# Attention block on one core: a fourth place for split tiles, a third for exponentials, the output tile evacuated in mid-pair, and x, residual and store DMAs issued by ACT

## The chip, the cores and the metric

The kernel runs on one core of one Trainium2 chip. The metric is the device time of one execution in microseconds (us); the time of a kernel is the median of its runs. TensorE is PE, VectorE is DVE, ScalarE is ACT, GpSimd is POOL and SyncE is SP, which here only issues DMAs. The engines run their own instruction streams and meet at semaphores.

## What is computed

Sixteen images of 512 channels and 32 x 32 places go through group normalisation, a projection to queries, keys and values, attention with 8 heads over the 1024 places, an output projection and a residual sum, all in float32.

```python
xn = group_norm(x, gn_gamma, gn_beta)                 # 32 groups
qkv = einsum('oc,bchw->bohw', qkv_w, xn) + qkv_b
q, k, v = split(qkv, 3, axis=1)                       # 8 heads of 64 channels, t = s = 1024
attn = softmax(einsum('bhdt,bhds->bhts', q, k) * hd ** -0.5, axis=-1)
h = einsum('bhts,bhds->bhdt', attn, v).reshape(b, c, h, w)
out = x + einsum('oc,bchw->bohw', proj_w, h) + proj_b
```

## The kernel before

Every matmul operand is kept as two parts, a high one and a low one, and a product is the sum of three matmuls (high x high, high x low, low x high), so that narrow types give float32 accuracy.

The unit of work is a **step**: one head and one tile of 128 query rows, 64 steps (`STEPS`) to an image. A step k (K counts over all images) goes through these stages: PE writes its 128 x 1024 scores into one of three PSUM slots (`pair_scores`, L879, two steps at a time, `scores[:, k % RING]` with `RING` = 3); DVE takes the row maximum (`row_max`, L457); ACT takes the exponential into `prob` and sums it (`exp`, L729); DVE forms the reciprocal (`recip`, L462 and L465); the high half of the normalised row goes to the tile `ps`, by ACT for even steps (`high_even`, L735) and by POOL for odd ones (`high_odd`, L675); DVE writes the low half (`low`, L469); SP issues a transposing DMA from `ps` to `pt` (L571); and after four steps (a unit) PE multiplies `pt` with the values (`prob_v`, L893), ACT and DVE evacuate the 128 x 256 result as `on_hi` (`out_high`, L740) and `on_lo` (`out_low`, L476).

The steps are done in pairs, p = 0 to 31 in an image, k = 2p. In the iteration p each engine does its part of the steps K+1, K+2 and K+3, in the order in which `batch(b)` writes it. Beside each pair runs one **chunk** of other matmul work (`slot(b, p)`): 128 x 512 of the queries and keys, of the values of this or the next image, or of the output projection of the image before (PROJ: p = 12 to 15 and 20 to 23). PE computes it into `mix` (L863, L851), ACT evacuates it to `fl` (`evacuate`, L722), and POOL splits it into its two parts or, for PROJ, adds the residual in `hs` (L655 to L668), one iteration later. The statistics of the next image's x run on DVE from p = 3 to 16, its normalisation on ACT from p = 17 to 23 (L796 and the high half `xn_hi`, L803) and on POOL from p = 20 to 23 (the low half `xn_lo`, L644).

Three kinds of buffer hold the pipeline. `ps` has three places, and step k uses `k % 3`; `staged_free` is the wait for the transposing DMA that last read the place. An image has 64 steps and 64 is not a multiple of three, so that the first step of the next image shares its place with step 63, the step just before it. `prob` has two places, one for even and one for odd steps, and `exp` of step k waits until `low` of step k-2 is done. `on_hi` and `on_lo` have a place for each image of a pair of images.

SP is one queue in program order: at the start of an image the 2 MB load of the next x (L532), and among the transposing DMAs the two residual loads at p = 9 and at p = 18 and one at p = 14, 15, 22 and 23 (L543), and the stores at p = 13 to 16 and 21 to 24 (L547, each after POOL has added the residual, `s_split`). A transposing DMA waits for its `low` and for the half of `pt` that it overwrites (`s_pv`). Image 0 and image 15 are written out; images 1 to 14 are a loop with a branch at its end, on every engine.

```python
            else:
                prev = (STEPS - 1, STEPS - 3, STEPS - 2)[k]
                unit = UNITS * b + prev // 4 - UNITS
            engine.wait_ge(s_pt[prev % 4], 16 * (unit + 1))
```

## Time and profile before

| | us |
|---|---|
| median of 3 runs | 3957.12 |
| lowest, highest | 3944.55, 3962.36 |
| the profiled execution, its own time | 3961.7 |
| span of the profiled execution | 3959.9 |
| DVE busy | 3245.8 (82%) |
| PE busy | 3161.6 (80%) |
| ACT busy | 2361.3 (60%) |
| POOL busy | 1560.2 (39%) |
| DMA queue of the data | 87.9% of 16 engines |

The span is that of the instructions; the time has 1.8 us around it. Busy is the time in which an engine executes; a wait at a semaphore isn't busy. The DMA share counts the time from a packet's start to its end, so that packets that wait for each other count too. The granted clock of PE was 0.941 of full speed on average. Each row of the trace gives a start in the span and a duration; the idle time of the engine just before stands in brackets with what ended it. A row of a stretch gives its bounds, its length, and the busy time (and instructions) of PE, its weight loads, DVE, ACT and POOL, then PE's granted clock, the DMA share and GB/s.

### The profile page before, as it was taken

What the parts mean: (1) busy time and instruction counts of PE and PEld (TensorE: products, weight loads), DVE (VectorE), ACT (ScalarE), POOL (GpSimd) and SP (SyncE); (2) the same over time, 40 slices, a digit from 0 to 9 for tenths busy, and PEclk for the clock granted to TensorE, in tenths of its full rate; (3) what the DMA queues carried; (4) which work ended last, traced back from release to release, by engine and by line L of the source; (5) the groups of instructions that cost most, each with busy time, mean ns of one, the idle gap of its engine ahead of it and who ended that gap; (6) DMA issues with size and microseconds to landing.
All of it is one profiled execution on the core that took longest, in us unless ns stands there. A gap on an engine that the chain in (4) does not pass through costs nothing.

```text
span 3959.9 us, 78374 instructions
## 1 busy us (share of the span) xinstructions
PE 3161.6 (80%) x26216; PEld 1997.3 (50%) x26216; DVE 3245.8 (82%) x5073; ACT 2361.3 (60%) x3513; POOL 1560.2 (39%) x1483
## 2 busy tenths in 40 slices
PE   4778888887888877888788787887888788787886
PEld 3545455554555545555454454544555455554653
DVE  7888879878797887978879788887988879788884
ACT  4665655656556565666656566565565655656663
POOL 2333343433334333344433434334343333434442
PEclk9999999999999999999999999999999999999998
DMA  2989899898998989989899898988989899998997
GB/s 71 175 149 170 165 165 168 161 167 165 166 161 165 167 167 165 170 157 178 164 166 172 166 164 166 168 169 169 166 163 171 168 161 165 165 170 168 157 192 151
DMA packets 2180403, 648.53 MB, mean 164 GB/s; under 512 B 2136640, under 2 KB 2136640, under 8 KB 2179904
## 3 DMA queue, kind: packets, MB, share of 16 engines
q1 hardware_dynamic: 2179904, 642.41, 87.9%
q8 instruction: 248, 4.06, 0.5%
q14 instruction: 251, 2.06, 0.2%
HBM read 71.84 MB, written 33.55 MB: 27 GB/s over the span
## 4 chain that ended last, share of the span: by engine, by line
DVE 28%; issue 24%; DMA 16%; ACT 13%; PE 11%; POOL 4%; SPq 3%; DVEq 0%; ACTq 0%; POOLq 0%
DMA pt<-ps 16%; DVE ps L469 10%; DVE small L457 9%; ACT prob L729 7%; ACT ps L735 5%; PE mix L863 3%; PE acc L893 3%; PE scores L879 3%; SPq L571 2%; DVE part L462 2%; POOL ps L675 2%; DVE rcp L465 2%; PE mix L851 1%; POOL hs L668 1%; DVE xstat L362 1%
## 5 line engine op out<-in xcount | busy, mean ns | idle before, releaser
L729 ACT ACTIVATE prob<-scores,small 128x1024 f32<-128x1024 f32 x1024 | 1138.6, 1112 | 1017.6 <-DVE small L457 852.6
L469 DVE SCALAR_TENSOR_TENSOR ps<-prob,rcp,ps 128x1024 f16<-128x1024 f32 x1024 | 1383.0, 1361 | 356.7 <-ACT ps L735 239.0
L675 POOL TENSOR_SCALAR ps<-prob,rcp 128x1024 f16<-128x1024 f32 x512 | 572.3, 1118 | 1974.9 <-DVE rcp L465 1677.3
L457 DVE TENSOR_REDUCE small<-scores 128x1 f32<-128x1024 f32 x1024 | 1202.1, 1215 | 101.6 <-PE scores L879 53.2
L893 PE MATMUL acc<-pt,v_hi 128*64 128x256 f16 x8192 | 785.2, 292 | 433.7 <-DVE on_lo L476 405.5
L735 ACT ACTIVATE ps<-prob,rcp 128x1024 f16<-128x1024 f32 x512 | 588.4, 1149 | 470.7 <-DMA pt<-ps 290.5
L893 PEld LDWEIGHTS acc<-pt,v_hi 128*64 128x64 f16 x8192 | 471.2, 116 | 633.8 <-issue 505.2
L893 PE MATMUL acc<-pt,v_lo 128*64 128x256 f16 x4096 | 627.9, 291 | 0.0
L879 PE MATMUL scores<-k_hi,q_hi 64*128 64x512 f32 x2048 | 469.5, 455 | 173.4 <-ACT prob L729 125.6
L879 PE MATMUL scores<-k_hi,q_lo 64*128 64x512 f32 x2048 | 415.5, 401 | 0.0
L722 ACT ACTIVATE fl<-mix,bias,inv 128x512 f32<-128x512 f32 x505 | 389.7, 772 | 43.0 <-PE mix L863 40.4
L879 PE MATMUL scores<-k_lo,q_hi 64*128 64x512 f32 x2048 | 413.7, 400 | 0.0
L879 PEld LDWEIGHTS scores<-k_hi,q_hi 64*128 64x128 f32 x2048 | 196.5, 188 | 396.6 <-issue 200.8
L863 PE MATMUL mix<-xn_hi,wt_hi 128*128 128x512 f16 x1016 | 284.4, 406 | 67.7 <-POOL xn_lo L644 37.2
L893 PEld LDWEIGHTS acc<-pt,v_lo 128*64 128x64 f16 x4096 | 273.1, 118 | 2.5
L863 PE MATMUL mix<-xn_lo,wt_hi 128*128 128x512 f16 x1016 | 273.0, 393 | 0.0
L863 PE MATMUL mix<-xn_hi,wt_lo 128*128 128x512 f16 x1016 | 267.3, 386 | 0.0
L644 POOL TENSOR_TENSOR xn_lo<-xs,xn_hi 128x1024 f16<-128x1024 f32 x64 | 137.9, 2155 | 287.5 <-ACT xn_hi L803 259.4
L462 DVE TENSOR_SCALAR part<-sums 128x1 f32<-128x1 f32 x1024 | 156.5, 153 | 113.7 <-ACT prob L729 17.6
L879 PEld LDWEIGHTS scores<-k_hi,q_lo 64*128 64x128 f32 x2048 | 198.8, 190 | 47.3
L879 PEld LDWEIGHTS scores<-k_lo,q_hi 64*128 64x128 f32 x2048 | 199.8, 191 | 23.5
L729 ACT ACTIVATION_READ_ACCUMULATOR prob<-scores,small 128x1 f32 x1024 | 197.9, 193 | 0.0
(108 smaller groups left out, 3430.5 us busy)
## 6 DMA issues: line engine op xcount, KB each, us to landing
xs<-in_x SPq DMA_DIRECT2D x16, 2048.0 KB, 8.2
hs<-in_x SPq DMA_DIRECT2D x128, 256.0 KB, 3.2
out<-hs SPq DMA_DIRECT2D x128, 256.0 KB, 2.3
pt<-ps SPq DMA_TRANSPOSE x1024, 4.5
pt<-in_L_conv_qkv_w SPq DMA_DIRECT2D x12, 256.0 KB, 2.6
pt<-in_L_conv_proj_w SPq DMA_DIRECT2D x4, 256.0 KB, 2.5
pt<-in_L_conv_gn_gamma SPq DMA_DIRECT2D x1, 256.0 KB, 3.7
pt<-in_L_conv_gn_beta SPq DMA_DIRECT2D x1, 256.0 KB, 4.5
```

The source lines that it names most:

```text
L457: dve.tensor_reduce(nmax[:, k % 4:k % 4 + 1], scores[:, k % RING, :], AX.X, ALU.max, negate=True).then_inc(s_max, 1)
L462: dve.tensor_scalar(part[:, k % 4:k % 4 + 1], sums[:, k % 4:k % 4 + 1], 1.0 / P_SCALE, None, ALU.mult).then_inc(s_part, 1)
L465: dve.reciprocal(rcp[:, k % 4:k % 4 + 1], part[:, k % 4:k % 4 + 1]).then_inc(s_rcp, 1)
L469: dve.scalar_tensor_tensor(out=ps[:, k % RING, 1, :], in0=prob[:, k % 2, :], scalar=rcp[:, k % 4:k % 4 + 1], in1=ps[:, k % RING, 0, :], op ...
L644: pool.tensor_tensor(xn_lo[:, c, :], xs[:, c, :], xn_hi[:, c, :], ALU.subtract).then_inc(s_xlo, 1)
L675: pool.tensor_scalar(ps[:, k % RING, 0, :], prob[:, 1, :], rcp[:, k % 4:k % 4 + 1], 1.0, ALU.mult, ALU.mult).then_inc(s_ph_odd, 1)
L722: act.activation(flat, mix[:] if bank is None else bank, ACT.Identity, scale=inv[:, t:t + 1], bias=bias[:, t:t + 1]).then_inc(s_ev, 1)
L729: act.activation(prob[:, k % 2, :], scores[:, k % RING, :], ACT.Exp, bias=nmax[:, k % 4:k % 4 + 1], scale=1.0, accum_out=sums[:, k % 4:k % ...
L735: act.activation(ps[:, k % RING, 0, :], prob[:, 0, :], ACT.Copy, scale=rcp[:, k % 4:k % 4 + 1]).then_inc(s_ph_even, 1)
L863: mm = pe.matmul(bank, WTT[w][:, c, t * P:(t + 1) * P], rhs, start=(e == 0), stop=(e == 11))
L879: mm = pe.matmul(scores[:, (k + head) % STEPS % RING, cols], qq[rows, p % 2, tile_], kk[rows, p % 2, cols], start=(n == 0), stop=(n == len ...
L893: mm = pe.matmul(acc[head * HD:(head + 1) * HD, 0, :], v[:, s, d:d + HD], pt[:, u % 2, head, part, s, :], start=(s == 0 and n == 0), stop= ...
```

## The change

`ps` gets a fourth place, indexed by `k % 4`, so that a step waits for the transposing DMA of the step four before it, over the border of two images too. `prob` gets a third place; `exp` of step k waits for `low` of step k-3 (k-2 for steps 1 and 63). The room comes from `on_hi` and `on_lo`, whose channel groups 2 and 3 are now shared by both images of a pair. In the iterations with an output tile, ACT evacuates its high half before `high_even` and DVE its low half between the two `low`. The loads of x (now at the end of iteration 0, not at the start of the image), the residual loads and the stores inside the images are issued by ACT, after the chunk's evacuation, with their waits. In batch 15's tail SP still issues them.

```diff
@@ -74,7 +74,7 @@
-        ps = sb("ps", [P, RING, 2, T], F16)
+        ps = sb("ps", [P, 4, 2, T], F16)
...
@@ -84,9 +84,9 @@
-        prob = sb("prob", [P, 2, T], F32)
-        on_hi = sb("on_hi", [P, 2 * CB * T], F16)
-        on_lo = sb("on_lo", [P, 2 * CB * T], F16)
+        prob = sb("prob", [P, RING, T], F32)
+        on_hi = sb("on_hi", [P, 6 * T], F16)
+        on_lo = sb("on_lo", [P, 6 * T], F16)
...
@@ -230,18 +230,26 @@
         def staged_free(engine, b, k):
-            first = isinstance(b, int) and b == 0
-            if k >= RING:
-                prev, unit = k - RING, UNITS * b + (k - RING) // 4
-            elif first:
+            if isinstance(b, int) and b == 0 and k < 4:
                 return
-            else:
-                prev = (STEPS - 1, STEPS - 3, STEPS - 2)[k]
-                unit = UNITS * b + prev // 4 - UNITS
-            engine.wait_ge(s_pt[prev % 4], 16 * (unit + 1))
+            engine.wait_ge(s_pt[k % 4], 16 * (UNITS * b + k // 4))
+
+        def prob_slot(k):
+
+            return 1 if k == STEPS - 1 else k % RING
+
+        def prob_user(k):
+
+            return {0: 4, 1: 2, STEPS - 1: 2}.get(k, RING)
+
+        def on_part(par, c, at, size):
+
+            if c < 2:
+                return bass.ds(par * (2 * T) + (c * T + at), size)
+            return slice((2 + c) * T + at, (2 + c) * T + at + size)
         def out_place(par, u):
-            return bass.ds(par * (CB * T) + (u // 4 * T + u % 4 * QT), QT)
+            return on_part(par, u // 4, u % 4 * QT, QT)
         def unit_at(b, p):
...
@@ -466,8 +474,8 @@
-                dve.scalar_tensor_tensor(out=ps[:, k % RING, 1, :], in0=prob[:, k % 2, :], scalar=rcp[:, k % 4:k % 4 + 1],
-                                         in1=ps[:, k % RING, 0, :], op0=ALU.mult,
+                dve.scalar_tensor_tensor(out=ps[:, k % 4, 1, :], in0=prob[:, prob_slot(k), :], scalar=rcp[:, k % 4:k % 4 + 1],
+                                         in1=ps[:, k % 4, 0, :], op0=ALU.mult,
...
@@ -496,13 +504,13 @@
                         row_max(K + 3, (k + 3) % STEPS)
                         recip(K + 2, (k + 2) % STEPS)
                     low(K + 1, k + 1, HALF_STEPS * b + k // 2 + 1)
+                    if p % 2 == 0 and not (first and p < 4):
+                        unit, u = unit_at(b, p - 1)
+                        out_low(unit, parity(b if p >= 4 else b + 1), u)
                     if more:
                         dve.wait_ge(s_rcp, K + 3)
                         low(K + 2, (k + 2) % STEPS, HALF_STEPS * b + k // 2 + 2)
                         recip(K + 3, (k + 3) % STEPS)
-                    if p % 2 == 0 and not (first and p < 4):
-                        unit, u = unit_at(b, p - 1)
-                        out_low(unit, parity(b if p >= 4 else b + 1), u)
                     if norm:
                         if 3 <= p < 11:
                             norm.stats(p - 3)
...
@@ -525,35 +533,31 @@
+        def load_x(engine, b):
+            hold(engine)
+            engine.dma_start(xs[:], xv[b]).then_inc(s_x_in, 16)
+        def chunk_view(dram, b, r8):
+            ot, h = r8 % 4, r8 // 4
+            return dram[b, :, ot, h * HALF:(h + 1) * HALF]
+        def load_residual(engine, b, r8):
+            hold(engine)
+            engine.dma_start(hs[:, r8 % 2, :], chunk_view(xv, b, r8)).then_inc(s_res[r8 % 2], 16)
+        def store(engine, b, r8):
+            hold(engine)
+            engine.dma_start(chunk_view(ov, b, r8), hs[:, r8 % 2, :]).then_inc(s_out[r8 % 2], 16)
+                    load_x(sp, 0)
...
@@ -568,34 +572,14 @@
-                sp.dma_start_transpose(out=dst, in_=ps[:, k % RING].rearrange("p l t -> p (l t)")).then_inc(s_pt[k % 4], 16)
+                sp.dma_start_transpose(out=dst, in_=ps[:, k % 4].rearrange("p l t -> p (l t)")).then_inc(s_pt[k % 4], 16)
-                if not last:
-                    sp.wait_ge(s_xlo, CB * (b + 1))
-                    load_x(b + 1)
-                    if not first:
-                        if p in (9, 18):
-                            for r in range(2):
-                                if p == 18:
-                                    sp.wait_ge(s_out[r], 16 * (4 * (b - 1) + 2))
-                                load_residual(b - 1, (p // 18) * 4 + r)
-                        if p == 27:
-                            for r in range(2):
-                                sp.wait_ge(s_out[r], 16 * 4 * b)
-                                hold(sp)
-                        if p >= 2 and slot(b, p - 2)[0] == PROJ and slot(b, p - 2)[2] % 4 < 2:
-                            what = slot(b, p - 2)[2]
-                            sp.wait_ge(s_out[what % 2], 16 * (4 * (b - 1) + what // 2 + 1))
-                            load_residual(b - 1, what + 2)
-                        if p >= 1 and slot(b, p - 1)[0] == PROJ:
-                            sp.wait_ge(s_split, number(b, p - 1) + 1)
-                            store(b - 1, slot(b, p - 1)[2])
...
@@ -672,7 +656,7 @@
-                pool.tensor_scalar(ps[:, k % RING, 0, :], prob[:, 1, :], rcp[:, k % 4:k % 4 + 1], 1.0,
+                pool.tensor_scalar(ps[:, k % 4, 0, :], prob[:, prob_slot(k), :], rcp[:, k % 4:k % 4 + 1], 1.0,
...
@@ -725,14 +709,14 @@
-                    act.wait_ge(s_pl, K - 1)
-                act.activation(prob[:, k % 2, :], scores[:, k % RING, :], ACT.Exp, bias=nmax[:, k % 4:k % 4 + 1],
+                    act.wait_ge(s_pl, K - prob_user(k) + 1)
+                act.activation(prob[:, prob_slot(k), :], scores[:, k % RING, :], ACT.Exp, bias=nmax[:, k % 4:k % 4 + 1],
-                act.activation(ps[:, k % RING, 0, :], prob[:, 0, :], ACT.Copy,
+                act.activation(ps[:, k % 4, 0, :], prob[:, prob_slot(k), :], ACT.Copy,
...
@@ -776,12 +760,12 @@
                     K, p = STEPS * b + k, k // 2
                     more = not (last and k >= STEPS - 2)
                     if more:
-                        exp(K + 2, (k + 2) % STEPS)
-                        high_even(b + (k + 2) // STEPS, (k + 2) % STEPS)
+                        exp(K + 2, (k + 2) % STEPS, not (first and k == 0))
                     if p % 2 == 0 and not (first and p < 4):
                         unit, u = unit_at(b, p - 1)
                         out_high(unit, parity(b if p >= 4 else b + 1), u)
                     if more:
+                        high_even(b + (k + 2) // STEPS, (k + 2) % STEPS)
                         exp(K + 3, (k + 3) % STEPS)
                     if active(b, p):
                         kind, db, what = slot(b, p)
...
@@ -789,6 +773,26 @@
+                    if not first:
+                        if p in (9, 18):
+                            for r in range(2):
+                                if p == 18:
+                                    act.wait_ge(s_out[r], 16 * (4 * (b - 1) + 2))
+                                load_residual(act, b - 1, (p // 18) * 4 + r)
+                        if p == 27:
+                            for r in range(2):
+                                act.wait_ge(s_out[r], 16 * 4 * b)
+                                hold(act)
+                        if p >= 2 and slot(b, p - 2)[0] == PROJ and slot(b, p - 2)[2] % 4 < 2:
+                            what = slot(b, p - 2)[2]
+                            act.wait_ge(s_out[what % 2], 16 * (4 * (b - 1) + what // 2 + 1))
+                            load_residual(act, b - 1, what + 2)
+                        if p >= 1 and slot(b, p - 1)[0] == PROJ:
+                            act.wait_ge(s_split, number(b, p - 1) + 1)
+                            store(act, b - 1, slot(b, p - 1)[2])
+                    if not last and p == 0:
+                        act.wait_ge(s_xlo, CB * (b + 1))
+                        load_x(act, b + 1)
...
```

The instructions of DVE in an iteration with an output tile (image 0, with the statistics of the next x), before:

```order
L457 TENSOR_REDUCE small<-scores 128x1 [waits s_scores] x2
L462 TENSOR_SCALAR part<-sums 128x1 [waits s_exp]
L465 RECIPROCAL rcp<-part 128x1 [waits s_part]
L469 SCALAR_TENSOR_TENSOR ps<-prob,rcp,ps 128x1024 [waits s_ph_odd]
L469 SCALAR_TENSOR_TENSOR ps<-prob,rcp,ps 128x1024 [waits s_ph_even,s_rcp]
L462 TENSOR_SCALAR part<-sums 128x1 [waits s_exp]
L465 RECIPROCAL rcp<-part 128x1 [waits s_part]
L476 SCALAR_TENSOR_TENSOR on_lo<-acc,on_hi 128x256 [waits s_onh]
```

The same iteration on DVE, now:

```order
L465 TENSOR_REDUCE small<-scores 128x1 [waits s_scores] x2
L470 TENSOR_SCALAR part<-sums 128x1 [waits s_exp]
L473 RECIPROCAL rcp<-part 128x1 [waits s_part]
L477 SCALAR_TENSOR_TENSOR ps<-prob,rcp,ps 128x1024 [waits s_ph_odd]
L484 SCALAR_TENSOR_TENSOR on_lo<-acc,on_hi 128x256 [waits s_onh]
L477 SCALAR_TENSOR_TENSOR ps<-prob,rcp,ps 128x1024 [waits s_ph_even,s_rcp]
L470 TENSOR_SCALAR part<-sums 128x1 [waits s_exp]
L473 RECIPROCAL rcp<-part 128x1 [waits s_part]
```

The low half of the output tile has moved ahead of one `low` and one reciprocal. The instructions of ACT in iteration 22 of an image in the loop, before:

```order
L729 ACTIVATE prob,sums<-scores,small 128x1024 [waits s_pl,s_max]
L735 ACTIVATE ps<-prob,rcp 128x1024 [waits s_rcp,s_pt3]
L740 ISA [waits s_pv]
L740 ACTIVATE on_hi<-acc 128x256
L726 REGISTER_ALU
L729 ACTIVATE prob,sums<-scores,small 128x1024 [waits s_pl,s_max]
L720 REGISTER_ALU [waits s_split]
L722 ACTIVATE fl<-mix,bias,inv 128x512 [waits s_chunk]
L802 REGISTER_ALU
L803 ACTIVATE xn_hi<-xs 128x1024 [waits s_xap]
```

The same iteration on ACT, now:

```order
L713 ACTIVATE prob,sums<-scores,small 128x1024 [waits s_pl,s_max]
L724 ACTIVATE on_hi<-acc 128x256 [waits s_pv]
L719 ACTIVATE ps<-prob,rcp 128x1024 [waits s_rcp,s_pt2]
L710 REGISTER_ALU
L713 ACTIVATE prob,sums<-scores,small 128x1024 [waits s_pl,s_max]
L704 REGISTER_ALU [waits s_split]
L706 ACTIVATE fl<-mix,bias,inv 128x512 [waits s_chunk]
L788 ISA
L546 ISA [waits s_out0]
L546 DMA hs<-in_x 128x512
L550 DMA out<-hs 128x512 [waits s_split]
```

The evacuation of the output tile stands ahead of `ps`, the wait of `ps` is for another semaphore of the transposing DMAs, and a residual load and a store stand behind the chunk's evacuation, each with a wait of its own.

## Rows read from the trace of the kernel before

**Rows 1.** The page's first part: busy time of each engine, share, instructions.
```profile
PE 3161.6 (80%) x26216; PEld 1997.3 (50%) x26216; DVE 3245.8 (82%) x5073; ACT 2361.3 (60%) x3513; POOL 1560.2 (39%) x1483
```

**Rows 2.** Waits: engine, line, waited for: us in total, times, longest.
```profile
ACT ps L735 <- DMA pt<-ps: 290.5, 135, 7.0
DVE ps L469 <- ACT ps L735: 239.0, 141, 6.7
DVE ps L469 <- POOL ps L675: 97.3, 61, 1.9
ACT prob L729 <- DVE ps L469: 155.4, 73, 3.0
PE acc L893 <- DVE on_lo L476: 405.5, 207, 4.7
```

**Rows 3.** Timeline at one border of two images: start, duration, engine, idle before.
```profile
2250.22 2.36 DVE L457 TENSOR_REDUCE small<-scores 128x1 f32<-128x1024 f32 x2 [0.89 <-PE scores L879]
...
2251.48 1.11 ACT L729 ACTIVATE prob<-scores,small 128x1024 f32<-128x1024 f32 x1 [2.35 <-DVE small L457]
...
2252.99 1.27 DVE L469 SCALAR_TENSOR_TENSOR ps<-prob,rcp,ps 128x1024 f16<-128x1024 f32 x1
...
2257.82 0.49 PE L879 MATMUL scores<-k_hi,q_hi 64*128 64x512 f32 x2 [3.48 <-issue]
...
2259.38 1.15 ACT L735 ACTIVATE ps<-prob,rcp 128x1024 f16<-128x1024 f32 x1 [6.69 <-DMA pt<-ps]
...
2260.02 0.64 PE L893 MATMUL acc<-pt,v_hi 128*64 128x256 f16 x4
...
2260.56 1.28 DVE L469 SCALAR_TENSOR_TENSOR ps<-prob,rcp,ps 128x1024 f16<-128x1024 f32 x1 [6.30 <-ACT ps L735]
...
2265.64 2.36 DVE L457 TENSOR_REDUCE small<-scores 128x1 f32<-128x1024 f32 x2 [3.54 <-issue]
```

**Rows 4.** Timeline of the next two iterations, behind the load of x.
```profile
2266.29 0.41 SPq L532 DMA_DIRECT2D xs<-in_x  x1
...
2272.92 0.64 PE L893 MATMUL acc<-pt,v_hi 128*64 128x256 f16 x4 [2.26 <-DVE on_lo L476]
...
2277.81 1.15 ACT L735 ACTIVATE ps<-prob,rcp 128x1024 f16<-128x1024 f32 x1 [2.87 <-DMA pt<-ps]
...
2279.59 0.40 PE L879 MATMUL scores<-k_hi,q_lo 64*128 64x512 f32 x2
```

**Rows 5.** Timeline of iteration 22 of an image: ACT, DVE and POOL.
```profile
2186.04 1.11 ACT L729 ACTIVATE prob<-scores,small 128x1024 f32<-128x1024 f32 x1
2186.15 2.13 POOL L644 TENSOR_TENSOR xn_lo<-xs,xn_hi 128x1024 f16<-128x1024 f32 x1 [4.07 <-ACT xn_hi L803]
...
2188.27 1.11 POOL L675 TENSOR_SCALAR ps<-prob,rcp 128x1024 f16<-128x1024 f32 x1
...
2189.41 3.47 DVE L469 SCALAR_TENSOR_TENSOR ps<-prob,rcp,ps 128x1024 f16<-128x1024 f32 x2 [1.78 <-POOL ps L675]
...
2191.78 1.11 ACT L729 ACTIVATE prob<-scores,small 128x1024 f32<-128x1024 f32 x1 [2.64 <-DVE ps L469]
...
2193.55 1.05 ACT L803 ACTIVATE xn_hi<-xs 128x1024 f16<-128x1024 f32 x1
2193.77 2.35 DVE L457 TENSOR_REDUCE small<-scores 128x1 f32<-128x1024 f32 x2
...
2195.02 1.11 ACT L729 ACTIVATE prob<-scores,small 128x1024 f32<-128x1024 f32 x1 [0.42 <-DVE small L457]
```

**Rows 6.** Busy time in two stretches of four iterations: 4 to 7, 21 to 24.
```profile
2060.20:2086.50 26.30, 23.05 (x231) 17.03 (x229) 24.48 (x39) 17.13 (x26) 11.50 (x13) 1.00 0.99 160
2175.60:2210.50 34.90, 24.52 (x192) 14.59 (x192) 26.05 (x35) 21.83 (x31) 17.83 (x12) 0.95 0.76 164
```
**Rows 7.** SP's issue of the residual loads: ns min/median/max.
```profile
L543 SPq DMA_DIRECT2D hs<-in_x x128: 327/502/1510, 390.1 to 3952.9; - x128
```

**Rows 8.** SP's issue of the transposing DMAs: ns min/median/max.
```profile
L571 SPq DMA_TRANSPOSE pt<-ps x1024: 1316/1989/6831, 97.1 to 3916.0; - x171
```

More of the change, by code:

```diff
@@ L555, in _ @@
                 if n == 2:
-                    load_x(0)
+                    load_x(sp, 0)
                 if n >= WRING:
@@ L612, in _ @@
                         sp.wait_ge(s_out[i], 16 * 4 * (B - 1))
-                        load_residual(B - 1, i)
+                        load_residual(sp, B - 1, i)
                 sp.wait_ge(s_split, NCH * (B - 1) + 24 + r + 1)
-                store(B - 1, r)
+                store(sp, B - 1, r)
                 if r < 6:
                     sp.wait_ge(s_out[r % 2], 16 * (4 * (B - 1) + r // 2 + 1))
-                    load_residual(B - 1, r + 2)
+                    load_residual(sp, B - 1, r + 2)
             for r in range(2):
@@ L861, in chunk_half @@
                     else:
-                        rhs = ON[a][:, bass.ds(par * (CB * T) + (c * T + h * HALF), HALF)]
+                        rhs = ON[a][:, on_part(par, c, h * HALF, HALF)]
                     mm = pe.matmul(bank, WTT[w][:, c, t * P:(t + 1) * P], rhs, start=(e == 0), stop=(e == 11))
```

14 lines of the change are left out of this document (removed).

## The prediction, made before the changed kernel was run

> **What bounds the kernel now.** I read four views in this order.
>
> First the page's busy shares [rows 1]: DVE 82%, PE 80%, ACT 60%, POOL 39%. No engine is full over the span, so the question is where DVE, the fullest, stands idle. In a quiet stretch it hardly does: over iterations 4 to 7, 26.30 us, it is busy for 24.48 [rows 6]. That stretch is DVE's own, and no buffer will shorten it by more than 1.8 us. Over iterations 21 to 24 it is busy for only 26.05 of 34.90 us [rows 6]. So the time is made of stretches with different limits, and only some have anything to give.
>
> Second, who waits for whom [rows 2]. DVE's `low` waits 239.0 us for ACT's high half, in 141 places, and 97.3 us for POOL's, in 61. ACT's high half in turn waits 290.5 us for the transposing DMA that last read its place in `ps`. Those 336.3 us are DVE's idle time in the softmax that these buffers own, about 8.5% of the span, and the ceiling of what they can return.
>
> Third, the border of two images [rows 3]. ACT has the exponential of the next image's step 0 at 2251.48, could write its high half at about 2253, and waits 6.69 us, until 2259.38, for a DMA. By the code this is the DMA of step 63, which can only start when the `low` at 2252.99 is done: 64 is not a multiple of three. DVE waits 6.30 us behind it, and then 3.54 us with nothing to wait for but the loop's branch. From the row maximum at 2250.22 to the next one at 2265.64 are 15.42 us.
>
> Fourth, iterations 21 to 24 [rows 5]. Here is a closed loop: POOL's `xn_lo` at 2186.15, its high half of an odd step at 2188.27, DVE's `low` at 2189.41, ACT's exponential at 2191.78, which waits 2.64 us because `prob` has two places, ACT's `xn_hi` at 2193.55, and then POOL again.
>
> **The change part by part**, against the profiled execution's 3961.7 us; there are 15 borders.
>
> *The fourth place, at the border.* The high half starts at about 2253.1 in place of 2259.38, and `low` ends at about 2255.7 (1.15 and 1.28 us long). What is late next: DVE now needs 3.80 us from the end of `low` (2261.84) through its branch to the row maximum (2265.64), so it would be ready at 2259.5; PE is later. Its scores for the next pair start at 2257.82, behind PE's own branch (3.48 us), and are done by 2260.02 [rows 3]; nothing of that hangs on `ps`. So the next row maximum comes at 2260.0 in place of 2265.64: 5.6 us, times 15: **-84 us**.
>
> *The fourth place, elsewhere.* Of the 239.0 us [rows 2] the borders hold 15 x 6.3 = 94.5, and 144.5 us are left. One case: the load of x, issued by SP at 2266.29, stands ahead of the transposing DMAs; ACT waits 2.87 us until 2277.81 [rows 4]. With four places the DMA has a whole pair more. But PE comes next: it waited 2.26 us for `on_lo` at 2272.92, and its scores end at 2279.59 + 0.40 = 2279.99 [rows 4], when DVE's `low` (2279.00 without the wait, 2277.8) would long be over. So the place alone gives little there.
>
> *The output tile in mid-pair.* It takes `on_lo` ahead of one `low` (1.28 us) and the small reciprocal, so that PE gets it some 1.5 us sooner. The 405.5 us that PE waits for `on_lo` [rows 2] are in odd iterations, and it is this that lets PE give way to DVE where the fourth place has taken DVE's wait. ACT's evacuation costs nothing: ahead of the high half ACT waits for the reciprocal anyway. It adds a wait for PE (`s_pv`) ahead of the high half; PE's values follow right behind its scores, and the exponential ends 2.4 us behind the row maximum's start (2250.22 to 2252.59), so PE should be through. Both edits together: zero to 144.5 us; I take two thirds, since one part of these waits is x itself, whose transfer still has to be made: **-96 us**.
>
> *The third place of `prob`.* It cuts `low` -> exponential out of the loop of rows 5; `ACT prob <- DVE ps` is 155.4 us in 73 waits [rows 2]. The loop that is left goes over two iterations. From `xn_lo` at 2186.15 to the row maximum at 2193.77 are 7.62 us, to the exponential at 2195.02 8.87. From an exponential to the end of `xn_hi` ACT needs 2194.60 - 2186.04 = 8.56 us, less the wait of 2.64: 5.92, and about 1.0 for the DMAs that it now issues: 6.9. Together 15.8 for two iterations, 7.9 each; now it is 34.90 / 4 = 8.7 [rows 6]. 0.83 x 4 x 15: **-50 us**. ACT's new wait for POOL (`s_split` ahead of a store) holds nothing up here by this reckoning: behind the end of `xn_hi` POOL needs 2.13 + 1.11 and the residual sum, half as wide as `xn_lo`, so about 1.1: 4.3 us. ACT arrives 5.92 - 1.05 = 4.9 us behind it. Queued behind that wait stand `xn_hi` and the next exponential, so it would bite in full.
>
> *DMAs issued by ACT.* Per image 8 residual loads, 8 stores and one x. No row shows a DMA issued by ACT. The nearest are SP's own: a residual load takes 0.33 / 0.50 / 1.51 us to issue [rows 7]. From below it may be nothing, where the sequencer issues under a running ACTIVATE; it can't be a gain on ACT. I take the median, 0.5. Nine of the 17 fall where ACT waits for row maxima anyway (iterations 0, 9, 13 to 16). The two at iteration 18 don't: 1.0 x 15 = **+15 us**. The six of iterations 21 to 24 are in the 6.9 above. At 1.51 the eight would cost 1.0 x 120 = 120 us more.
>
> *SP loses them.* SP's waits for POOL and DVE no longer stand ahead of transposing DMAs. That gain lies inside the two terms above. x on a queue of its own shares the engines with the transposing DMAs: +1 us an image, **+15 us**, between 0 and the 2.87 of rows 4.
>
> The Trainium skill, "DMA: Bandwidth & Descriptors", section "Issuing engines are not separate DMA queues", says that DMAs of different engines run on the same 16 DMA engines, and that issuing from several saves only issue time. By it the x load costs the transposing DMAs as much as before; no row here shows two issuing queues at once. Its section "Queues, rings and completion order" adds that an engine takes turns between queues packet by packet. That is the second rival below.
>
> Sum: -84 - 96 - 50 + 15 + 15 = -200, so 3961.7 - 200 = 3761.7. The median of the runs lies 4.6 below the profiled execution: **3757 us**.
>
> **The rivals.**
>
> *x and PE keep the rest.* The border gains, the waits elsewhere don't: x slows the transposing DMAs in flight by as much as it delayed them, and PE's chain sets odd iterations. -84 + 0 - 50 + 30 = -104: 3853. For it: the granted clock dips in some stretches (0.95 in rows 6), and PE is busy 23.05 of 26.30 us. Against it: four places give a pair of steps, some 6.5 us, of slack, and the wait seen is 2.87.
>
> *All idle time goes.* The 336.3 us of rows 2, less 15: 3636. Against it: PE's scores at 2260.0 are in the way at every border.
>
> *ACT is stopped by DMA issue: slower than before.* If both sequencers share what generates descriptors, a DMA of ACT waits until the transposing DMA that SP is issuing is through: 1.99 us at the median, up to 6.83 [rows 8]. ACT's exponentials queue behind it, then DVE. On the path are 8 issues an image, 120 in all. Without issue cost the gain is 84 + 96 + 60 = 240 us; it is gone at 240 / 120 = 2.0 us each. At 1.99 + 0.50 = 2.5 they cost 300: +60, 4017. For it: SP issues transposing DMAs more than half of the time (1024 x 1.99 = 2038 us). Against it: SP's own loads, which stand right behind them, took 1.51 us at most [rows 7].
>
> **How the numbers follow.** Forecast 0.66; x and PE keep the rest 0.16; all idle time goes 0.08; ACT stopped 0.10. The predicted time is the forecast's. Downwards, no issue cost and all of the 144.5 give 3757 - 15 - 48 = 3694; upwards, 1.51 us an issue gives 3757 + 120 = 3877, which takes in the rival at 3853. So 3690 to 3880 holds the first two cases, 0.82. A measurement of this kernel can tell about 0.5%, 20 us, from no change. Faster by more: the first three but for a small part of each, 0.86; within 0.5%: 0.05, between the cases; slower: 0.09.
>
> **What would show it.** The border: row maximum to row maximum about 10 us, with no DMA wait of `ps` and PE's scores as the releaser. `DVE ps <- ACT ps` under 60 us. Iterations 21 to 24 about 31.5 us long. `ACT prob <- DVE ps` gone. ACT's DMA issues near 0.5 us; if their median is over 2, the last rival is right. `PE acc <- DVE on_lo` far below 405.5. DVE's busy time unchanged near 3246, with its share up to about 86%. Wrong would be: ACT idle behind POOL's split, or x landing so late that PE waits for `pt`.

## The result, and the profile after

The changed kernel takes 3642.27 us (median of 4 runs, 3628.34 to 3650.15), the kernel before 3952.6 us on the same occasions. The ratio is 0.921, with a 95% interval of 0.917 to 0.925: 310 us faster. The direction was forecast, the size was not: 3757 us with a range down to 3690.

The busy times of the changed kernel, for [rows 1]:

```profile
span 3647.2 us, 77911 instructions
PE 3126.4 (86%) x26216; PEld 1981.6 (54%) x26216; DVE 3228.4 (89%) x5073; ACT 2339.5 (64%) x3513; POOL 1586.0 (43%) x1483
```

DVE does the same work in nearly the same busy time; its idle time falls from 3959.9 - 3245.8 = 714.1 us to 3647.2 - 3228.4 = 418.8 us. The waits of the changed kernel, for [rows 2], as engine, line, what it waited for, total, times and longest:

```profile
ACT ps L719 <- DMA pt<-ps: 85.2, 43, 8.1
DVE ps L477 <- ACT ps L719: 19.8, 40, 1.6
DVE ps L477 <- POOL ps L659: 85.7, 61, 7.8
ACT prob L713 <- DVE ps L477: 4.1, 15, 0.3
PE acc L897 <- DVE on_lo L484: 21.6, 46, 2.9
...
PE acc L897 <- DMA pt<-ps: 142.3, 77, 7.6
```

DVE's wait for ACT's high half is down from 239.0 to 19.8 us, that for POOL's only from 97.3 to 85.7. PE hardly waits for `on_lo` any more (405.5 to 21.6); in its place it waits for the transposed tiles themselves. DVE's two waits have lost 230.8 us together, and its idle time 295.3. So 64.5 us of idle time went that these rows never held. Most of it was in gaps too short for the view of waits: added up over the trace, DVE's idle times of at most 0.15 us each are 177.2 us before and 127.8 after, 49.4 less.

The border of two images in the changed kernel, for [rows 3]:

```profile
2072.30 2.36 DVE L465 TENSOR_REDUCE small<-scores 128x1 f32<-128x1024 f32 x2 [2.52 <-PE scores L883]
...
2075.07 2.58 DVE L477 SCALAR_TENSOR_TENSOR ps<-prob,rcp,ps 128x1024 f16<-128x1024 f32 x2
...
2079.02 0.51 PE L883 MATMUL scores<-k_hi,q_hi 64*128 64x512 f32 x2 [2.35 <-issue]
...
2081.45 0.64 PE L897 MATMUL acc<-pt,v_hi 128*64 128x256 f16 x4
...
2082.41 2.36 DVE L465 TENSOR_REDUCE small<-scores 128x1 f32<-128x1024 f32 x2 [4.40 <-PE scores L883]
```

The two `low` follow each other at 2075.07, and what ends DVE's wait is now PE's scores behind PE's branch. From row maximum to row maximum are 10.11 us where they were 15.42.

The two stretches of [rows 6], iterations 4 to 7 and 21 to 24 (length, then busy time of PE, weight loads, DVE, ACT, POOL, PE's clock, DMA share, GB/s):

```profile
1889.55:1914.50 24.95, 24.47 (x264) 19.25 (x261) 23.92 (x39) 17.01 (x26) 11.38 (x13) 1.00 1.05 178
2004.80:2034.30 29.50, 22.85 (x194) 13.32 (x191) 25.99 (x35) 21.24 (x31) 18.24 (x12) 1.00 0.94 197
```

The quiet stretch is 1.35 us shorter and the other 5.4 us.

To see all places at once, take the start of every pair's first row maximum in the trace, and the distance from the one in iteration p to the next pair's, averaged over images 1 to 14. Summed over groups of iterations, in us for an image:

| iterations | before | after | only_places | only_mid | only_prob | only_actdma |
|---|---|---|---|---|---|---|
| 30, 31, 0 (border) | 29.27 | 24.49 | 24.17 | 29.64 | 29.25 | 28.63 |
| 1 to 3 (x arrives) | 21.74 | 22.62 | 23.38 | 21.27 | 21.92 | 27.43 |
| 4 to 10 (statistics) | 46.79 | 43.74 | 46.38 | 45.56 | 47.39 | 48.20 |
| 11 to 16 | 49.61 | 48.03 | 49.44 | 47.09 | 49.46 | 48.07 |
| 17 to 20 | 26.29 | 23.78 | 25.78 | 26.14 | 26.34 | 25.59 |
| 21 to 24 | 35.43 | 30.39 | 35.37 | 36.45 | 32.50 | 36.06 |
| 25 to 29 | 32.82 | 29.30 | 31.01 | 32.00 | 33.04 | 34.16 |
| image | 241.96 | 222.36 | 235.53 | 238.16 | 239.90 | 248.12 |

Only the border and iterations 21 to 24 behave about as forecast. Iterations 1 to 3 lose a little (their 22.62 is an average over two kinds of image, see below), and some 11 us an image come from the rest, the "quiet" stretches among them.

### The profile page after: what moved, and what is told of

It reads as the page before. It is cut to its first block, busy times and chain, and to the rows that moved or that the text cites. A ratio compares the mean times of both kernels' runs of the same rounds, so it can differ in the third digit from the quotient of the medians.

```text
span 3647.2 us, 77911 instructions
## 1 busy us (share of the span) xinstructions
PE 3126.4 (86%) x26216; PEld 1981.6 (54%) x26216; DVE 3228.4 (89%) x5073; ACT 2339.5 (64%) x3513; POOL 1586.0 (43%) x1483
## 4 chain that ended last, share of the span: by engine, by line
DVE 34%; issue 26%; PE 13%; ACT 9%; DMA 8%; SPq 6%; POOL 4%; POOLq 0%; DVEq 0%; ACTq 0%
DVE ps L477 13%; DVE small L465 10%; DMA pt<-ps 7%; SPq L575 5%; ACT prob L713 5%; PE mix L867 5%; PE scores L883 4%; PE acc L897 3%; ACT ps L719 3%; DVE part L470 2%; DVE rcp L473 2%; POOL ps L659 2%; DVE on_lo L484 2%; DVE xstat L410 1%; POOL hs L652 1%
## 5 line engine op out<-in xcount | busy, mean ns | idle before, releaser
L477 DVE SCALAR_TENSOR_TENSOR ps<-prob,rcp,ps 128x1024 f16<-128x1024 f32 x1024 | 1427.0, 1401 | 117.7 <-POOL ps L659 85.7
L465 DVE TENSOR_REDUCE small<-scores 128x1 f32<-128x1024 f32 x1024 | 1202.7, 1216 | 111.8 <-PE scores L883 93.7
L897 PE MATMUL acc<-pt,v_hi 128*64 128x256 f16 x8192 | 771.8, 289 | 174.9 <-DMA pt<-ps 142.3
L897 PEld LDWEIGHTS acc<-pt,v_hi 128*64 128x64 f16 x8192 | 456.7, 115 | 381.6 <-issue 281.8
L897 PE MATMUL acc<-pt,v_lo 128*64 128x256 f16 x4096 | 609.6, 286 | 0.0
L883 PE MATMUL scores<-k_hi,q_lo 64*128 64x512 f32 x2048 | 426.2, 412 | 0.0
L883 PE MATMUL scores<-k_lo,q_hi 64*128 64x512 f32 x2048 | 422.8, 409 | 0.0
L897 PEld LDWEIGHTS acc<-pt,v_lo 128*64 128x64 f16 x4096 | 262.2, 117 | 4.0
L473 DVE RECIPROCAL rcp<-part 128x1 f32<-128x1 f32 x1024 | 168.1, 164 | 35.2
```

Of the source, the lines that this page charges most:

```text
L465: dve.tensor_reduce(nmax[:, k % 4:k % 4 + 1], scores[:, k % RING, :], AX.X, ALU.max, negate=True).then_inc(s_max, 1)
L473: dve.reciprocal(rcp[:, k % 4:k % 4 + 1], part[:, k % 4:k % 4 + 1]).then_inc(s_rcp, 1)
L477: dve.scalar_tensor_tensor(out=ps[:, k % 4, 1, :], in0=prob[:, prob_slot(k), :], scalar=rcp[:, k % 4:k % 4 + 1], in1=ps[:, k % 4, 0, :], o ...
L883: mm = pe.matmul(scores[:, (k + head) % STEPS % RING, cols], qq[rows, p % 2, tile_], kk[rows, p % 2, cols], start=(n == 0), stop=(n == len ...
L897: mm = pe.matmul(acc[head * HD:(head + 1) * HD, 0, :], v[:, s, d:d + HD], pt[:, u % 2, head, part, s, :], start=(s == 0 and n == 0), stop= ...
```

## One part at a time

The first four runs make one part of the change alone, all with the smaller layout of `on_hi` and `on_lo`. What the layout costs by itself no run shows.

**only_mid**, the output tile in mid-pair. On DVE (ACT likewise):

```diff
                     low(K + 1, k + 1, HALF_STEPS * b + k // 2 + 1)
+                    if p % 2 == 0 and not (first and p < 4):
+                        unit, u = unit_at(b, p - 1)
+                        out_low(unit, parity(b if p >= 4 else b + 1), u)
                     if more:
```

> The kernel before with one part of the change alone: the output tile's halves evacuated in mid-pair on ACT and DVE (on_hi and on_lo have the change's smaller layout). Theory 1, the prediction's: the early evacuation only serves PE, which gets on_lo some 1.5 us sooner, and DVE hardly waits for PE in the kernel before; so little alone, at most 25 us: 3930 to 3950 us. Theory 2, from the traces: in the iterations with an output tile ACT's 0.36 us stood between the high half and the second exponential, in a chain that set DVE's pace there (6.83 us from row maximum to row maximum before, 6.31 after), and it now lies under ACT's wait for the reciprocal; 0.5 us in some 14 iterations of 16 images, so about 110 us alone: 3840 us.

3907.13 against 3962.83 us, ratio 0.987 (0.9848 to 0.9893). 56 us: between the two theories. In it iterations 4, 6 and 8 take 6.31 us where they took 6.83 to 6.90, exactly as in the full change; but iterations 5, 7 and 9 and the border are no shorter.

**only_places**, the fourth place of `ps`:

```diff
-        ps = sb("ps", [P, RING, 2, T], F16)
+        ps = sb("ps", [P, 4, 2, T], F16)
...
+            engine.wait_ge(s_pt[k % 4], 16 * (UNITS * b + k // 4))
```

> The kernel before with a fourth place for ps alone. The prediction priced the border at 84 us and the waits elsewhere at up to 144 us, most of which were to need the early output tile as well, since PE was to be next. Theory 1: border only, about 3865 us. Theory 2: places alone take the waits elsewhere too, about 3800 us.

3852.54 us, ratio 0.9733 (0.9708 to 0.9758): 110 us. The border holds 5.1 us an image, 76 us; elsewhere little, near theory 1. DVE's wait for ACT's high half is down to 31.9 us, but three others take over:

```profile
PE acc L897 <- DVE on_lo L484: 362.3, 207, 5.4
ACT prob L733 <- DVE ps L477: 156.4, 65, 3.0
DVE small L465 <- PE scores L883: 142.4, 128, 5.2
```

PE waits for `on_lo` nearly as long as before (405.5 us), and DVE now waits 142.4 us for PE's scores, in 128 places.

**only_prob**, the third place of `prob`:

```diff
-                    act.wait_ge(s_pl, K - 1)
+                    act.wait_ge(s_pl, K - prob_user(k) + 1)
```

> The kernel before with a third place for prob alone. Theory 1, the prediction's: it opens the loop xn_lo, high half, low, exponential, xn_hi of iterations 21 to 24; 50 us: 3900 us, and the wait ACT prob <- DVE ps is gone. Theory 2: with three places of ps the step after has nowhere to go, and DVE still waits for POOL's high half behind xn_lo: under 20 us, about 3940 us.

3924.54 us, ratio 0.9909 (0.9886 to 0.9932): 38 us, 2.9 us an image of it in iterations 21 to 24, and the wait `ACT prob <- DVE ps` is gone. Nearer to theory 1.

**only_actdma**, the DMAs issued by ACT:

```diff
+                    if not last and p == 0:
+                        act.wait_ge(s_xlo, CB * (b + 1))
+                        load_x(act, b + 1)
```

> The kernel before with the loads of x, the residual loads and the stores issued by ACT alone. Theory 1, the prediction's: 30 us lost (15 for issue time on ACT, 15 for x beside the transposing DMAs) less something at iteration 1: 3950 to 3980 us. Theory 2: SP's waits for POOL and DVE ahead of transposing DMAs were a cost of their own (157.9 us of SP's idle time was for POOL's residual sum), so it gains alone: 3910 to 3930 us.

4051.44 us, ratio 1.0236 (1.0212 to 1.0259): 89 us slower, outside both theories. Of the 6.2 us an image, 5.5 are in iteration 1, which takes 13.6 us. There, with x issued by ACT on its own queue beside the transposing DMAs:

```profile
2065.34 17.80 SPq L581 DMA_TRANSPOSE pt<-ps  x4
...
2066.05 0.42 ACTq L544 DMA_DIRECT2D xs<-in_x  x1
...
2078.69 1.15 ACT L725 ACTIVATE ps<-prob,rcp 128x1024 f16<-128x1024 f32 x1 [8.79 <-DMA pt<-ps]
...
2079.87 1.28 DVE L483 SCALAR_TENSOR_TENSOR ps<-prob,rcp,ps 128x1024 f16<-128x1024 f32 x1 [8.41 <-ACT ps L725]
```

ACT's issue takes 0.42 us; it is not ACT that is stopped. The transposing DMAs in flight beside x are held up, by 8.79 us where [rows 4] had 2.87 with x in front of them on one queue. x itself takes 12.2 to 15.6 us to land in 13 of the 14 images of the loop, where it took 8.0 to 9.2 before, and iteration 1 takes 13.5 us or more in these; in the one image left it lands in 9.3 us, and iteration 1 takes 5.7. It also starts later, 5.0 us behind the row maximum (2061.08 to 2066.05) where it was 0.65; in only_places SP issues it just as late, and it lands in 8.3 to 9.0 us, so that the later start doesn't explain the slow landing. What the start does to the wait isn't separated.

Alone, the four make -56 - 110 - 38 + 89 = -115 us; together -310. Each part was measured with the kernel before beside it. The parts need each other.

## One part left out

**no_places, no_mid, no_prob, no_actdma** are the changed kernel with one of these edits taken back, as in the diffs above with + and - exchanged.

> The changed kernel with three places for ps, all else as changed. If the fourth place is worth the border (84 us) and the waits elsewhere (up to 144 us), this stands 100 to 220 us above the changed kernel's 3642 us: about 3800 us. If the parts are worth no more together than alone, the difference equals what only_places gained.

> The changed kernel with the output tile evacuated at the end of the pair, as before. Theory 1 (it serves PE alone): 25 to 50 us above 3642, odd iterations longer, with PE acc <- DVE on_lo back to some 400 us and even iterations at 6.3 us. Theory 2 (it takes ACT's 0.36 us out of the chain too): 110 us or more above, about 3760 us, and even iterations back to 6.8 us.

> The changed kernel with two places for prob. The prediction's 50 us come back in iterations 21 to 24: about 3690 us. A rival: these iterations are set by POOL and PE as well, and it is under 20 us.

> The changed kernel with all DMAs issued by SP, as before. Theory 1, the prediction's: ACT's issues and x on a second queue cost 30 us, so without them 3610 us. Theory 2: it helps that SP's waits for POOL's sum no longer stand ahead of transposing DMAs: 3660 us or more. Iteration 2, where the changed kernel loses 2 to 4 us an image to the load of x (8.67 us in place of 6.3), should tell: if that is due to two queues taking turns, it falls back to 6.3 here.

| left out | us | ratio to before | above 3642 | border | 1-3 | 4-10 | 11-16 | 17-20 | 21-24 | 25-29 |
|---|---|---|---|---|---|---|---|---|---|---|
| places | 3879.83 | 0.9783 (0.9735 to 0.9831) | +238 | 29.21 | 23.86 | 45.61 | 46.40 | 27.52 | 30.78 | 33.22 |
| mid | 3781.23 | 0.9543 (0.9526 to 0.956) | +139 | 23.88 | 23.86 | 46.25 | 49.58 | 25.52 | 31.41 | 31.06 |
| prob | 3724.08 | 0.9421 (0.9364 to 0.9477) | +82 | 24.38 | 21.99 | 43.87 | 45.33 | 23.86 | 36.38 | 29.76 |
| actdma | 3636.17 | 0.9181 (0.9165 to 0.9197) | -6 | 24.45 | 22.59 | 43.74 | 45.77 | 23.73 | 31.41 | 29.37 |

The column of differences compares medians of different occasions. By the ratios, each with the kernel before beside it, the four are +227, +132, +83 and -11 us. For `prob` the size is uncertain: its four runs lie in two pairs, 3704 and 3705 us, 3743 and 3748 us, which are 62 to 106 us above 3642, and the stretches are those of a run of the lower pair.

The fourth place is worth 238 us here and 110 alone. With the other edits in, and three places, DVE waits 341.5 us for ACT's high half, more than the 239.0 it waited before: a faster chain runs harder into the same wall. `prob`'s place is worth 82 us by the medians; in the run with the trace iterations 21 to 24 lose 6.0 us an image and iterations 11 to 16 give 2.7 back. The early output tile is worth 139 us, somewhat more than theory 2 said, in stretches in which I had seen nothing to gain; its even iterations are back at 6.83 to 6.91 us, but odd ones lose too, so that the size alone doesn't settle the cause. And who issues the DMAs makes no difference in the sum: the intervals of no_actdma and of the changed kernel overlap, and iteration 2 stays at 9.27 us with x on SP. Single iterations do differ (iteration 21 takes 10.44 us in place of 8.64, iterations 11 to 16 2.3 us less).

## The border, and which half of the early output tile counts

**border_wait** adds the old border's wait to the changed kernel, for step 0 alone:

```diff
             engine.wait_ge(s_pt[k % 4], 16 * (UNITS * b + k // 4))
+            if k == 0:
+                engine.wait_ge(s_pt[3], 16 * (UNITS * b))
```

> The changed kernel with one wait more: the high half of an image's step 0 also waits for the transposing DMA of the image before's step 63, which is what the three places made it do at a border and nowhere else. The prediction's border term says the iteration before the border goes from about 10.3 us back to some 15.5, so 15 x 5 = 75 to 84 us: 3720 us. A rival: with the other edits in place the branch and PE hide part of it, under 40 us.

3704.85 us, ratio 0.9344 (0.9317 to 0.9371): 63 us above the changed kernel, 53 by the ratios, less than forecast. Its iteration 31 takes 15.34 us on average in place of 10.27, which is 76 us over 15 borders; iteration 2 gets 2 us an image shorter (7.97 in place of 10.02), which hides part of it. ACT waits again as it did in [rows 3], 8.21 us at the border looked at:

```profile
2112.77 1.15 ACT L721 ACTIVATE ps<-prob,rcp 128x1024 f16<-128x1024 f32 x1 [8.21 <-DMA pt<-ps]
...
2113.95 1.28 DVE L479 SCALAR_TENSOR_TENSOR ps<-prob,rcp,ps 128x1024 f16<-128x1024 f32 x1 [7.83 <-ACT ps L721]
```

The mechanism of the border term is shown: one wait put back, for one step, brings back the length of the iteration.

**mid_act_only** is the changed kernel with ACT's half of the early evacuation kept, and DVE's moved back to the end of the pair:

```diff
-                    if p % 2 == 0 and not (first and p < 4):
-                        unit, u = unit_at(b, p - 1)
-                        out_low(unit, parity(b if p >= 4 else b + 1), u)
...
                         recip(K + 3, (k + 3) % STEPS)
+                    if p % 2 == 0 and not (first and p < 4):
+                        unit, u = unit_at(b, p - 1)
+                        out_low(unit, parity(b if p >= 4 else b + 1), u)
```

> The changed kernel with ACT's evacuation of the output tile in mid-pair kept, and DVE's put back to the end of the pair. If the gain of the early output tile is ACT's chain (0.36 us out of the way of the second exponential), even iterations stay near 6.4 us and little is lost: 3660 us. If it is PE, which waits for on_lo, or DVE's own order, most of the 139 us comes back: 3740 to 3780 us, with PE acc <- DVE on_lo at some 400 us.

3751.04 us, ratio 0.9489 (0.9465 to 0.9513): 109 of the 139 us are DVE's half, and 30 ACT's (110 and 21 by the ratios). The first theory falls, and so does my own second one of only_mid in its size: ACT's 0.36 us in the chain is real but the smaller part. One iteration shows both. DVE before, in mid_act_only, and in the changed kernel, from the first `low` to the next row maximum, in the first two with the end of ACT's second exponential:

```profile
2069.43 2.65 DVE L469 SCALAR_TENSOR_TENSOR ps<-prob,rcp,ps 128x1024 f16<-128x1024 f32 x2
...
2071.92 0.20 ACT L729 ACTIVATION_READ_ACCUMULATOR prob<-scores,small 128x1 f32 x1
...
2072.15 0.15 DVE L462 TENSOR_SCALAR part<-sums 128x1 f32<-128x1 f32 x1
2072.34 0.16 DVE L465 RECIPROCAL rcp<-part 128x1 f32<-128x1 f32 x1
2072.57 0.42 DVE L476 SCALAR_TENSOR_TENSOR on_lo<-acc,on_hi 128x256 f32 x1
2072.91 0.68 DVE L362 BATCH_NORM_STATS2 xstat<-xs 128x6 f32<-128x512 f32 x1
2073.51 1.21 DVE L457 TENSOR_REDUCE small<-scores 128x1 f32<-128x1024 f32 x1
```

```profile
1952.11 2.65 DVE L477 SCALAR_TENSOR_TENSOR ps<-prob,rcp,ps 128x1024 f16<-128x1024 f32 x2
...
1954.34 0.19 ACT L713 ACTIVATION_READ_ACCUMULATOR prob<-scores,small 128x1 f32 x1
...
1954.67 0.15 DVE L470 TENSOR_SCALAR part<-sums 128x1 f32<-128x1 f32 x1
1954.86 0.17 DVE L473 RECIPROCAL rcp<-part 128x1 f32<-128x1 f32 x1
1955.09 0.42 DVE L484 SCALAR_TENSOR_TENSOR on_lo<-acc,on_hi 128x256 f32 x1
...
1956.03 1.21 DVE L465 TENSOR_REDUCE small<-scores 128x1 f32<-128x1024 f32 x1
```

```profile
1892.30 1.27 DVE L477 SCALAR_TENSOR_TENSOR ps<-prob,rcp,ps 128x1024 f16<-128x1024 f32 x1
1893.48 0.42 DVE L484 SCALAR_TENSOR_TENSOR on_lo<-acc,on_hi 128x256 f32 x1
1893.82 1.28 DVE L477 SCALAR_TENSOR_TENSOR ps<-prob,rcp,ps 128x1024 f16<-128x1024 f32 x1
1895.01 0.15 DVE L470 TENSOR_SCALAR part<-sums 128x1 f32<-128x1 f32 x1
1895.19 0.17 DVE L473 RECIPROCAL rcp<-part 128x1 f32<-128x1 f32 x1
1895.27 0.68 DVE L370 BATCH_NORM_STATS2 xstat<-xs 128x6 f32<-128x512 f32 x1
1895.86 1.21 DVE L465 TENSOR_REDUCE small<-scores 128x1 f32<-128x1024 f32 x1
```

Each is an iteration with an output tile and a piece of the statistics. The same instructions of DVE take 4.08, 3.92 and 3.56 us.

ACT's half gives the first difference. Before, the sum of the second exponential is out at 2071.92 + 0.20 = 2072.12, and the reciprocal's first instruction starts right behind it, 2.72 us after the first `low`; in mid_act_only the sum is out at 1954.53, earlier than needed, and that distance is 2.56 us.

DVE's half gives the second. Ahead of `on_lo` at the end of the pair DVE stands empty for some 0.07 us, and the instruction behind the reciprocal starts 0.23 us after the reciprocal's start; without `on_lo` there it starts after 0.08. All told `on_lo` costs 0.49 us there: 0.57 us from the reciprocal's start to the statistics, less 0.08. In the middle it costs 0.15 us (2.71 us from the first `low` to the reciprocal's first instruction in place of 2.56): it starts while `low` is still draining (1893.48, before 1892.30 + 1.27), and part of its 0.34 us is time in which DVE otherwise stands between the two `low`, which take 2.65 us together, 0.10 more than 1.27 + 1.28. The view of waits names none in any of this.

Where there are no statistics it is PE: iterations 25, 27 and 29 take 6.12, 6.26 and 6.29 us in mid_act_only and 5.73, 5.77 and 5.66 in the changed kernel, and the waits name it, first in mid_act_only, then in the changed kernel:

```profile
PE acc L897 <- DVE on_lo L484: 286.8, 162, 7.9
...
DVE small L465 <- PE scores L883: 159.9, 141, 5.2
```

```profile
DVE small L465 <- PE scores L883: 93.7, 43, 5.3
```

PE's wait for `on_lo` goes from 286.8 to the 21.6 us above, and DVE's wait for PE's scores from 159.9 to 93.7, 66 us. DVE's idle times of at most 0.15 us each go from 157.0 to 127.8, 29 us. So of the 109 us PE's lead is the larger part and DVE's own order the smaller.

## The load of x

What the changed kernel does worse is iteration 2, 10.02 us on average. The average is one of two kinds: in images 3 to 12 x lands within 8.4 to 9.0 us and the iteration takes 8.2 to 8.9; in images 1, 2, 13 and 14 x lands after 13.1 to 15.7 us and the iteration takes 12.9 to 14.6. With x on SP's queue (no_actdma) no load in the loop takes over 9.6 us, and the iteration takes 8.6 to 9.9 in every image. By the averages of the two kinds, 13.8 and 8.5 us, the late ones cost an estimated 21 us in all. What makes a load late is open. Around the iteration, in an image of the first kind:

```profile
2083.93 18.20 SPq L575 DMA_TRANSPOSE pt<-ps  x5
2087.00 0.42 ACTq L538 DMA_DIRECT2D xs<-in_x  x1
...
2097.40 1.12 POOL L659 TENSOR_SCALAR ps<-prob,rcp 128x1024 f16<-128x1024 f32 x1 [5.87 <-DVE rcp L473]
2098.56 1.60 DVE L477 SCALAR_TENSOR_TENSOR ps<-prob,rcp,ps 128x1024 f16<-128x1024 f32 x1 [1.43 <-POOL ps L659]
2098.95 1.15 ACT L719 ACTIVATE ps<-prob,rcp 128x1024 f16<-128x1024 f32 x1 [1.93 <-DMA pt<-ps]
```

POOL's 5.87 us are put down to a reciprocal that was done at 2094.34, 3.06 us before POOL starts; what POOL's order has left to wait for is the transposing DMA of its place.

**x_quarters** loads x in four DMAs, one in each of iterations 0 to 3:

```diff
-                    if not last and p == 0:
-                        act.wait_ge(s_xlo, CB * (b + 1))
-                        load_x(act, b + 1)
+                    if not last and p < CB:
+                        if p == 0:
+                            act.wait_ge(s_xlo, CB * (b + 1))
+                        load_x(act, b + 1, p)
```

> The changed kernel with the load of x in four DMAs of 0.5 MB, issued by ACT at iterations 0, 1, 2 and 3, each with a semaphore of its own. Iteration 2 takes 10.0 us on average in the changed kernel where its neighbours of its kind take 6.3, and POOL and ACT wait for transposing DMAs there. If the 2 MB in one piece hold up two pairs of transposing DMAs, quarters are short enough to fit in the slack of the fourth place: iteration 2 near 6.3 us, about 50 us gained: 3590 us. If it is the bytes alone that cost, the same 3.7 us are spread over four iterations and nothing is gained: 3640 us.

3597.34 us, ratio 0.9088 (0.9073 to 0.9104): 45 us faster than the changed kernel and the fastest of all. Iteration 2 falls to 6.76 us, iteration 3 rises from 6.92 to 8.04. So it isn't the bytes alone that cost; some of the price has moved on. The pieces are also spread over four iterations, and no run separates their size from their spacing. Part of the gain is in the late images: iteration 2 takes 6.1 to 9.3 us here, and in none 12.9 or more.

**x_quarters_sp** does the same with every DMA on SP.

> As x_quarters, but every DMA is issued by SP, in the order of the transposing ones. no_actdma was level with the changed kernel (3636 against 3642 us); if the queue makes no difference, this is level with x_quarters, about 3590 us. If a queue of its own helps short loads past the transposing DMAs, it is 20 us or more slower than x_quarters.

3631.65 us, ratio 0.9167 (0.9139 to 0.9195): 34 us behind x_quarters. Once the pieces are small, it is worth something that ACT issues. Iteration 5 (7.85 against 6.23 us, with ACT waiting 2.16 us an image for transposing DMAs there in place of 0.24) and iteration 21 (10.47 against 8.39) hold more than all of it; the others give back 1.9 us an image (iteration 22: 5.84 against 6.95). Iteration 21 isn't x: it loses as much in no_actdma, with x in one piece, and it is where residual loads and stores stand. The run moves these and x together, so that x's own share isn't shown.

## Why the prediction was wrong

Its terms, in us over the whole run, beside what the stretches show (15 images' worth, from the table):

| term | predicted | shown |
|---|---|---|
| border | -84 | 15 x (24.49 - 29.27) = -72 |
| iterations 21 to 24 | -50 | 15 x (30.39 - 35.43) = -76 |
| elsewhere, fourth place and output tile, less costs of issue and x | -96 + 30 = -66 | 15 x (167.48 - 177.26) = -147 |

- **What bounds the kernel: wrong in one sentence.** "That stretch is DVE's own, and no buffer will shorten it by more than 1.8 us" was true in its letter (26.30 to 24.95) and led me to price it at nothing. Seven iterations of statistics gave 3.05 us an image, 46 us over 15 images.
- **The border: right.** The next late one was PE behind its branch, as forecast, and border_wait brings the wait back.
- **Elsewhere: mis-sized, and the bound itself was at fault.** This is the step that failed: "Both edits together: zero to 144.5 us", of which I took two thirds. These stretches gave 147 us with the costs of issue and x already paid, against the 66 forecast. The top end was DVE's idle time behind one named wait, that for ACT's high half outside the borders. It can't hold what the early output tile does to DVE's own sequence (0.36 us of 3.92 in the rows above), nor all of DVE's wait for PE's scores, which the early `on_lo` keeps 66 us lower (mid_act_only) and which is not a wait of `low`. "ACT's evacuation costs nothing" was right as a cost and overlooked the gain, 30 us: ACT's 0.36 us had stood in the way of the second exponential. The fourth place alone gained little there, as I wrote, because PE was next: it took nearly all of the wait (31.9 us left of 239.0), and the time went into others. Which way both edits work was forecast; their size was not.
- **The third place: right in mechanism, too small.** `ACT prob <- DVE ps` went from 155.4 to 4.1 us. Leaving it out costs 82 us by the medians, 62 to 106 by the single runs, not 50. Iterations 22 and 23 take 6.94 and 6.88 us and not 7.9: I had let every iteration wait for POOL, and beyond iteration 21 DVE hardly does (0, 0.34 and 0.49 us an image in iterations 22 to 24, where it was 1.78, 1.32 and 1.54).
- **DMAs issued by ACT: too dear.** I had put +30 us on the issues and on x's second queue; taking all DMAs back to SP changes the time by 6 us, within the intervals. So some 24 of the 110 us by which the sum falls short are here. The price of an issue was 0.35 to 0.42 us, not 0.50:

```profile
L546 ACTq DMA_DIRECT2D hs<-in_x x120: 334/345/1125, 369.8 to 3556.1; - x120
L550 ACTq DMA_DIRECT2D out<-hs x120: 350/367/931, 398.1 to 3562.1; - x120
```

  The rival in which ACT stands behind SP's transposing DMAs is dead: 1.125 us at most. ACT does wait for POOL's sum, which I had at nothing: 9.1 us in 13 places.
- **x: the rival was half right.** On average x costs about as much on either queue (22.62 and 22.59 us in iterations 1 to 3), as the Trainium skill, "DMA: Bandwidth & Descriptors", section "Issuing engines are not separate DMA queues", would have it. Image by image it doesn't: on ACT's queue four of the 14 loads in the loop took 13.1 to 15.7 us to land, on SP's none over 9.6. That the fourth place would take it up was wrong: it moved the stall from iteration 1 (8.09 to 5.69 us) to iteration 2 (6.40 to 10.02), and it does so with x on SP too (5.98 and 9.47 us in only_places). (The prediction speaks of it as the second rival; it is the first of its list.)
- **The count.** I took 15 images for every term, and the three rows above come to 295 of the 310 us. There are 16 images, and the one at the front, without a border before it, gained too: its row maxima, with the border behind it, span 206.2 us where they spanned 226.5.
- **All idle time goes**, 3636 us, comes nearest in its number and for the wrong reason: 105.5 of its 336.3 us are still there, and some 43 of them are new: DVE waits 3.09 us an image for POOL in iteration 2, behind x.

## What to carry to other kernels

A bound on a gain that is made of named waits holds only for edits that remove these waits and nothing else. An edit that changes the order in a chain must be priced on the whole distance from one turn to the next, small gaps and overlaps included: here 0.35 to 0.5 us a turn, in every second one. And when two engines are nearly as full as each other (82% and 80% here), edits have to be priced together: alone, these made 115 us, together 310 (the DMAs on ACT lost 89 alone and nothing clear together).

A ring whose size doesn't divide the number of steps in a loop has one place where its depth is one; look there first. A large load beside a stream of small ones on which a ring depends was cheaper here in four pieces, one to an iteration.

## What was not expected of the hardware

Two queues were not always equal to one for a 2 MB load. In only_actdma, beside x on ACT's queue, the wait behind the transposing DMAs was 8.79 us, against 2.87 with x in front on the same queue; over images 1 to 14, iteration 1 takes 13.57 us against 8.09. In no_places, with three places and x on ACT's queue too, x landed within 8.5 to 9.9 us in every image and iteration 1 took 10.5 us on average; in the changed kernel it was late in four images of 14. So the second queue can cost a load of this size some 4 to 7 us, and didn't always; what decides it is open. SP's longest issue of a transposing DMA is 12.0 us in the changed kernel, where it was 6.83 in [rows 8] and is 8.3 in no_actdma:

```profile
L575 SPq DMA_TRANSPOSE pt<-ps x1024: 1636/2200/12007, 95.8 to 3603.3; - x171
```

Iteration 30 got longer in the changed kernel, 8.03 us on average in place of 7.24. In one image PE's last scores wait for an exponential, 2.35 us where it was 1.39 before, and then run at the lower of the two clock levels, 1.2 GHz, 0.63 us a pair of matmuls where it was 0.40. The row of the stretch of these scores, with a granted clock of 0.52, stands behind them:

```profile
2069.34 0.79 PE L883 MATMUL scores<-k_hi,q_hi 64*128 64x512 f32 x2 [2.35 <-ACT prob L713]
...
2071.64 0.63 PE L883 MATMUL scores<-k_hi,q_lo 64*128 64x512 f32 x2
```

```profile
2069.20:2071.90 2.70, 2.56 (x12) 1.81 (x12) 0.54 (x3) 0.76 (x2) 1.83 (x3) 0.52 1.08 200
```

Before, the granted clock of the same scores was 1.00. Other images of the same run differ: PE stands idle 2.1 to 2.35 us ahead of these scores in all 14 images of the loop, and in four of them they run at full speed all the same and the iteration takes 7.31 us; in the others it takes up to 8.58. mid_act_only, which moves only DVE's `on_lo` back, takes the longer idle time away: 1.26 us, full speed and 7.07 to 7.09 us in all 14. In no_actdma the idle time is as long as in the changed kernel, 2.1 to 2.35 us, but the scores are slower in two images only. So every slow one follows an idle time of over 2 us, and such an idle time alone doesn't bring it; what else does was not found.
